# Attention scores: each head's q and k rows in a row tile of their own, jobs of two heads over three bank pairs

### Which function is being tuned?

```python
q = (x @ Wq.T + bq).reshape(B, T, H, D)          # B=8, T=512, H=16, D=8
k = (x @ Wk.T + bk).reshape(B, T, H, D)
v = (x @ Wv.T + bv).reshape(B, T, H, D)
scores = jnp.einsum('bqhd,bkhd->bhqk', q, k) * attn_scale[0]
scores = jnp.where(mask[None, None], -jnp.inf, scores)   # inside a chunk of 64 a key after its query, and all keys of earlier chunks
attn = jax.nn.softmax(scores, axis=-1)
out = jnp.einsum('bhqk,bkhd->bqhd', attn, v).reshape(B, T, C)
return out @ Wo.T + bo
...
x = x + _layernorm(_L0_attn_ref(_layernorm(x), ...))
x = x + _layernorm(_L0_ffn_ref(_layernorm(x), ...))
```

### What was edited?

Each head gets 32 partitions (a row tile) of one tensor `qk`: 24 rows of q or k, two rows for the shift, and zeros. The rows are put in order by writing q and k to a DRAM tensor and reading a group back with one transfer. A score product of a head now contracts over its 24 (or 26) rows alone. Both kinds of scores go in jobs of two heads, one bank for each head, over three pairs of banks that both kinds use in turn; a group has six jobs of either kind. The mask matmul opens the sum, in four column tiles where a values product stands ahead of it, and the product is added to it. q goes through the array along with the shift rows, and ScalarE writes all 128 partitions back to `qk`. `pt` has two halves, for even and odd groups, with the exponentials of the last two key tiles side by side.

```diff
-ROWS = 3 * HG * D
-ROWS_SHIFTED = ROWS + 2 * HG
...
-
-
-
-USES = ["xT", "q", "k", "oproj", "v", "xfT", "logits"]
+SLOT = 32
+ROWS = 3 * D
+ROWS_SHIFTED = ROWS + 2
+
+
+NR = 6
+
+
+def pair_of_scores(r):
+
+    return 2 * r % 3
+
+
+def pair_of_scores_T(r):
+
+    return (2 * r + 1) % 3
+
+
+PT_TILE = (8, 8, 4, 0)
+PT_AT = (256, 0, 128, 0)
+
+USES = ["xT", "sh0", "q", "k", "sh1", "oproj", "v", "sh2", "xfT", "logits", "sh3"]
 TAIL = ("oproj", "xfT", "logits")
 STAGE = ("xT", "q", "k", "v")
 FIRST_USES = [u for u in USES if u not in TAIL]
...
-        km = sb("km", [P, G, HG, T], F32R)
-        qd = sb("qd", [P, G, T], F32R)
+        pt = sb("pt", [P, 2, 3 * HG, T])
+        qk = sb("qk", [P, G, 2, T], F32R)
+        qk_kept = nc.dram_tensor("qk_kept", [H, SLOT, 2, T], F32, kind="Internal").ap()
+        ident_r = sb("ident_r", [P, P], F32R)
+        qrows_r = sb("qrows_r", [P, P], F32R)
...
-        ps_a = [ctx.enter_context(nc.psum_tensor(f"ps_a{i}", [P, 1024], F32)) for i in range(2)]
-        ps_b = [ctx.enter_context(nc.psum_tensor(f"ps_b{i}", [P, 512], F32)) for i in range(2)]
+        ps_a = [ctx.enter_context(nc.psum_tensor(f"ps_a{i}", [P, 1024], F32)) for i in range(3)]
+        ps_b = [ps_a[2][:, 512 * i:512 * i + 512] for i in range(2)]
...
+            def write_q(s, number):
+
+                sp.wait_ge(misc_evacuated, number + 1)
+                carry_wait()
...
+                pairs = qk_kept[:, 0:2 * D, 0, :].rearrange("h (d i) t -> h d i t", i=2)
+                sp.dma_start(pairs, qk_split[:, 0, :, :].bitcast(F32)).then_inc(qk_written, 16)
+                sp.dma_start(qk_kept[:, 2 * D:ROWS, 0, :], qk_split[:, 0, 0, :].bitcast(F32)).then_inc(qk_written, 16)
...
+            def write_k(number):
...
+                pairs = qk_kept[:, 0:2 * D, 1, :].rearrange("h (d i) t -> h d i t", i=2)
+                sp.dma_start(pairs, qk_split[:, 1, 0, :].bitcast(F32).unsqueeze(1).broadcast_to([P, 2, T])
+                             ).then_inc(qk_written, 16)
+                sp.dma_start(qk_kept[:, 2 * D:ROWS, 1, :], qk_split[:, 1, 1, :].bitcast(F32)).then_inc(qk_written, 16)
+
+            def read_group(s, g):
+
+                if not (isinstance(s, int) and s == 0):
+                    sp.wait_ge(st_ready, s * (G * NR) + (NR * (g + 1) - G * NR))
+                    carry_wait()
+                sp.wait_ge(qk_written, s * 64 + 96)
+                carry_wait()
+                sp.dma_start(qk[:, g, :, :].bitcast(F32),
+                             qk_kept[HG * g:HG * (g + 1), :, :, :].rearrange("j r w t -> (j r) w t")
+                             ).then_inc(qk_in[g], 16)
+
+            write_q(0, use_number(None, "q"))
...
+            def scores(b, g, u, pair, in_columns=False):
+
+                t, heads = u // 2, (2 * (u % 2), 2 * (u % 2) + 1)
+                banks = [ps_a[pair][:, T * i:T * i + T] for i in range(2)]
+                spans = [(t, 0)] if t < 2 else [(2, 0), (3, 2 * P)]
+                for bank in banks:
+                    diag = bank[:, 0:P] if t < 2 else bank.rearrange("p (s x) -> p s x", s=2)[:, :, 0:P]
+                    mask = mask_bf[:, :] if t < 2 else mask_bf[:, :].unsqueeze(1).broadcast_to([P, 2, P])
+                    if in_columns:
+                        for c in range(0, P, 32):
+                            nc.tensor.matmul(diag[c:c + 32], ident_bf[:, c:c + 32], mask, start=True, stop=False,
+                                             skip_group_check=True)
+                    else:
+                        nc.tensor.matmul(diag, ident_bf[:, :], mask, start=True, stop=False, skip_group_check=True)
                 if u == 0:
-                    pe.wait_ge(kq_in[g], b * (16 * GROUP_DMAS) + 16 * GROUP_DMAS)
-                width = T - P * t
-                pitch = 512 if width > 256 else width
-                a = ps_a[u % 2]
...
+                for t, at in spans:
+                    for j, bank in zip(heads, banks):
+                        rows = slice(SLOT * j, SLOT * j + ROWS)
+                        last = nc.tensor.matmul(bank[:, at:at + T - P * t], qk[rows, g, 0, P * t:P * t + P],
+                                                qk[rows, g, 1, P * t:T], start=False, stop=True,
+                                                skip_group_check=True)
                 last.then_inc(scores_ready, 1)
 
...
+            def shift_rows(b, g, number):
+
+
+                bank = claim_misc(number)
+                nc.tensor.matmul(bank, qrows_r[:, :], qk[:, g, 0, :], start=True, stop=False)
+                pe.wait_ge(shift_split, b * G + (g + 1))
                 for t in range(NT):
-                    last = nc.tensor.transpose(ps_b[0][0:2 * HG, P * t:P * t + P], shift[:, t, :], ident)
-                last.then_inc(shift_in_psum, 1)
-
...
+            def scores_T(b, g, r):
+
+                claim_for_scores_T(b, g, r)
+                heads = (2 * (r % 2), 2 * (r % 2) + 1)
+                spans = [(3, 0)] if r < 2 else [(2, 0)] if r < 4 else [(1, 0), (0, 2 * P)]
+                for k, at in spans:
+                    width = P * (k + 1)
+                    for i, j in enumerate(heads):
+                        rows = slice(SLOT * j, SLOT * j + ROWS_SHIFTED)
+                        bank = ps_a[pair_of_scores_T(r)][:, T * i:T * i + T]
+                        last = nc.tensor.matmul(bank[:, at:at + width], qk[rows, g, 1, P * k:P * k + P],
+                                                qk[rows, g, 0, 0:width], start=True, stop=True)
                 last.then_inc(st_ready, 1)
 
...
+                    for r in range(NR):
+                        in_columns = False
+                        if tail or g:
+                            if r == 1:
+                                values(*before, 3)
+                            if r == 3:
+                                values(*before, 2)
+                            if r == 4:
+                                values(*before, 1)
+                                values(*before, 0)
+                            in_columns = r in (1, 3, 4)
...
+                        if r == 5 and follower(b, g, stage):
+                            shift_rows(*follower(b, g, stage), use(f"sh{g}"))
+                        ahead = scores_ahead_of(b, g, stage, r)
+                        if ahead:
+                            claim_for_scores(b, g, r)
+                            scores(*ahead, pair_of_scores(r), in_columns)
+                        if r == 0:
+                            pe.wait_ge(misc_evacuated, shifted(g) + 1)
+                        scores_T(b, g, r)
...
+            def place_shift(g, number):
+
+                act.wait_ge(misc_ready, number + 1)
+                nc.scalar.activation(qk[:, g, 0, :], ps_m[:, :], ACT.Identity).then_inc(misc_evacuated, 1)
+
+            def exponentials(b, g, r):
+
                 n = b * G + g
...
+                if r == 0 and not (isinstance(n, int) and n < 2):
+
+                    act.wait_ge(pv_done, n * NT - NT)
+                act.wait_ge(st_ready, n * NR + (r + 1))
+                k = (3, 3, 2, 2, 1, 1)[r]
+                width = P * (k + 1) if k > 1 else 3 * P
+                h = 2 * (r % 2)
+                src = ps_a[pair_of_scores_T(r)][:, :].rearrange("p (h q) -> p h q", q=T)[:, :, 0:width]
+                to = slice(PT_TILE[k] + h, PT_TILE[k] + h + 2)
+                nc.scalar.activation(pt[:, g % 2, to, PT_AT[k]:PT_AT[k] + width], src, ACT.Exp
                                      ).then_inc(exps_done, 1)
 
...
-            def maxima(b, g, u):
-                t, heads = MAX_UNITS[u]
+            def maxima(b, g, u, pair):
                 n = b * G + g
                 if u == 0 and not (isinstance(n, int) and n < 2):
...
-                nc.vector.tensor_reduce(negmax[:, g % 2, t, heads[0]:heads[0] + len(heads)], src, AX.X, ALU.max,
-                                        negate=True).then_inc(maxes_done, 1)
+                dve.wait_ge(scores_ready, n * NR + (u + 1))
+                h = 2 * (u % 2)
+                banks = ps_a[pair][:, :].rearrange("p (h k) -> p h k", k=T)
+                for t, at in [(u // 2, 0)] if u < 4 else [(2, 0), (3, 2 * P)]:
+                    last = nc.vector.tensor_reduce(negmax[:, g % 2, t, h:h + 2], banks[:, :, at:at + T - P * t], AX.X,
+                                                   ALU.max, negate=True)
+                last.then_inc(maxes_done, 1)
 
...
             def mask_exponentials(b, g, upper):
 
                 n = b * G + g
...
-                                            ).then_inc(masks_done, 1)
-                    pool.wait_ge(masks_done, n * 6 + ((0 if upper else 3) + part + 1))
+                count = n * 8 + (0 if upper else 3)
+                for diag in ([pt[:, g % 2, 0:2 * HG, 3 * P:T]] if upper else
+                             [pt[:, g % 2, 2 * HG:, P:2 * P], pt[:, g % 2, 2 * HG:, 2 * P:3 * P]]):
+                    for part in range(2):
```

(121 more changed lines are left out.)

380 lines of the change are left out of this document (121 added, 259 removed).

### Where does the old version spend its time?

How to read it: one execution, slowest core, us unless ns; L and a number is a source line. 1 busy time by engine, 2 the same in 40 slices (tenths; PEclk the granted TensorE clock), 3 DMA queues, 4 the chain that set the end, 5 groups by cost and what they waited for, 6 DMA issues and landing times.

```text
span 636.6 us, 12182 instructions
## 1 busy us (share of the span) xinstructions
PE 570.9 (90%) x3466; PEld 365.3 (57%) x3466; DVE 462.7 (73%) x894; ACT 359.3 (56%) x642; POOL 306.4 (48%) x449
## 2 busy tenths in 40 slices
PE   3588999999999999999999998868998879999993
PEld 2254555555555555555555554435876568888882
DVE  3776666866876876877866767895687987667764
ACT  3056676666667567567567665635547344555451
POOL 5714444534634634634633543543564446555653
PEclk9679999989999999999989999969999989999998
DMA  8420322322332332322322324011102011011001
GB/s 255 116 38 19 84 59 65 85 79 69 83 83 69 82 79 72 84 71 79 83 65 76 87 59 155 34 50 55 33 2 82 0 51 47 3 50 49 8 9 33
DMA packets 29934, 41.45 MB, mean 65 GB/s; under 512 B 7345, under 2 KB 12113, under 8 KB 29777
## 3 DMA queue, kind: packets, MB, share of 16 engines
q1 hardware_dynamic: 29904, 41.11, 24.3%
HBM read 13.56 MB, written 14.94 MB: 45 GB/s over the span
## 4 chain that ended last, share of the span: by engine, by line
PE 56%; DVE 17%; issue 9%; ACT 7%; POOL 5%; DMA 2%; SPq 2%; ACTq 0%; DVEq 0%; POOLq 0%
PE ps_b L526 10%; PE ps_o L542 10%; PE ps_a L493 8%; PE ps_a L453 4%; PE ps_a L455 4%; PE ps_a L454 4%; DVE negmax L989 3%; PE ps_a L496 3%; DVE after L951 3%; DVE bst L941 2%; ACT pt L799 2%; PE ps_o L453 2%; PE ps_o L454 2%; POOL rstd L1304 2%; PE ps_o L455 2%
## 5 line engine op out<-in xcount | busy, mean ns | idle before, releaser
L799 ACT ACTIVATE pt<-ps_b 128x512 f32<-128x512 f32 (+1 forms) x352 | 190.5, 558 | 121.6 <-PE ps_b L526 117.1
L989 DVE TENSOR_REDUCE negmax<-ps_a 128x2 f32<-128x1024 f32 (+2 forms) x192 | 197.1, 1041 | 55.1 <-PE ps_a L496 53.0
L526 PE MATMUL ps_b<-qd,km 104*128 104x256 f32 (+3 forms) x512 | 167.3, 388 | 9.1 <-ACT pt L799 4.5
L1427 POOL TENSOR_TENSOR km<-pt,km 128x512 fp32r<-128x512 f32 x72 | 93.4, 1297 | 85.4 <-ACT km L889 84.3
L526 PEld LDWEIGHTS ps_b<-qd,km 104*128 104x128 f32 x512 | 84.6, 195 | 80.2 <-ACT pt L799 39.4
L493 PE MATMUL ps_a<-km,qd 96*128 96x512 f32 (+1 forms) x352 | 115.5, 403 | 15.1 <-DVE negmax L989 8.0
L1327 POOL TENSOR_SCALAR_AFFINE_SELECT pt<-pt 64x512 f32<-64x512 f32 x128 | 88.2, 689 | 69.8 <-ACT pt L799 49.5
L542 PE MATMUL ps_o<-pt,vaug 128*32 128x512 f32 (+3 forms) x1024 | 96.8, 452 | 2.6 <-POOL pt L1332 2.6
L882 ACT ACTIVATE pt<-ps_a,b13c 128x512 f32<-128x512 f32 x72 | 49.2, 685 | 61.4 <-PE ps_a L455 60.5
L493 PEld LDWEIGHTS ps_a<-km,qd 96*128 96x128 f32 x352 | 63.3, 199 | 22.0 <-DVE negmax L989 12.1
L1222 DVE SCALAR_TENSOR_TENSOR pt<-ps_a,b13c,pt 128x512 f32<-128x512 f32 x64 | 47.8, 747 | 37.3 <-PE ps_b L664 27.2
(11 more groups left out here) (143 smaller groups left out, 755.0 us busy)
## 6 DMA issues: line engine op xcount, KB each, us to landing
o_kept<-o_raw SPq DMA_DIRECT2D x32, 256.0 KB, 2.0
qd<-qk_split SPq DMA_DIRECT2D x32, 128.0 KB
km<-qk_split SPq DMA_DIRECT2D x128, 32.0 KB
qd<-qk_split SPq DMA_DIRECT2D x32, 64.0 KB
km<-qk_split SPq DMA_DIRECT2D x128, 16.0 KB
oT_in<-o_kept SPq DMA_DIRECT2D x8, 256.0 KB, 3.4
after<-inv_kept SPq DMA_DIRECT2D x8, 256.0 KB, 3.2
xfT_kept<-xfs_hi SPq DMA_DIRECT2D x8, 256.0 KB, 2.1
```

Of the source, the lines that this page charges most:

```text
L526: last = nc.tensor.matmul(bank[:, i * width:i * width + width], km[0:ROWS_SHIFTED, g, j, P * k:P * k + P], qd[0:ROWS_SHIFTED, g, 0:width], ...
L799: nc.scalar.activation(pt[:, k, heads[0]:heads[0] + len(heads), T - width:T], src, ACT.Exp).then_inc(exps_done, 1)
L989: nc.vector.tensor_reduce(negmax[:, g % 2, t, heads[0]:heads[0] + len(heads)], src, AX.X, ALU.max, negate=True).then_inc(maxes_done, 1)
L1427: nc.gpsimd.tensor_tensor(h_lo[p % 3], hbuf[p % 3], h_hi[p % 3].bitcast(F32), ALU.subtract).then_inc(h_split, 1)
```

### How fast was the old version?

| what | value |
|---|---|
| median of three runs | 639.17 us (638.99 to 648.81) |
| the profiled execution | 638.62 us, its span 636.6 us |
| TensorE, matmul | 570.9 us busy, 90% of the span |
| TensorE, weight load | 365.3 us, 57% |
| VectorE | 462.7 us, 73% |
| ScalarE | 359.3 us, 56% |
| GpSimd | 306.4 us, 48% |
| mean granted clock of TensorE | 0.961 |

### What happened to the run time?

Slower: a run takes 3.5% more time than it did.

The changed kernel took 665.63 us (median of five runs, 657.68 to 667.47); the kernel before took 640.32 us beside it. The ratio is 1.0353, with a 95% interval of 1.0307 to 1.0398: slower. The profiled execution took 657.68 us.

What follows compares the result with a forecast made beforehand. TensorE's instruction order was taken as the bound: 12.0 us a group, less 2.2, plus 0.5, gave 10.3; 0.4 of stalls made 10.7. 32 times 1.3 us saved 42 us, giving 597 us (572 to 632).

Steps and rivals of the forecast that it cites:

- 32 groups each 1.3 us shorter: Attention stage: each of 32 head groups takes 10.7 us in place of 12.0 us, 42 us in all.
- the case for a slower kernel: Row tiles do not overlap, clock falls as TensorE waits on the pairs; 12.7 us a group, 661 us; chance 0.13.
- the sum of 10.7 us a group: Predicted time of a head group: TensorE's part 10.3 us, plus 0.4 us of stalls through normalisation.
- 32 loads of 195 ns a group: Weight loads of the two score products on TensorE, claimed to stay: 6.2 us a group.
- 2.2 us saved by the overlap: Score products of two heads side by side: half of the at best 4.4 us a group counted as saved.
- 0.5 us more for the shift: Extra cost a group because q is now copied through the array: about 0.5 us.
- five fewer starts: ScalarE's exponentials: five starts a group fewer, about 0.17 us each; ScalarE was not expected to bound.
- off the path: Staging q and k through DRAM was claimed to lie a batch ahead; no time was counted for it.
- The further stalls of TensorE, through normalisation: Three pairs leave VectorE and ScalarE one filled job ahead, so normalisation stalls TensorE at times: 0.4 us a group.

### Why was the prediction wrong?

I forecast 597 us, as 32 groups each 1.3 us shorter. It came out at 665.6 us, 3.5% slower than before.

The main cause is the granted clock, and what lowers it is the row-tiled score products. In the changed kernel the clock was 0.81 to 0.84 on average in place of 0.96, at the lower level for about four tenths of the attention stage. When the score products of the changed kernel were contracted over all 128 rows, with the jobs, the banks and the transfers kept, the clock was 0.97 and the time 649.1 us: faster than with row tiles, although no two products ran side by side any more. When the score products of the kernel before were cut to 32 rows, with the order of the work kept, the clock fell to 0.64 to 0.67 and the time rose to 887 to 923 us. There TensorE never waited between 100 and 600 us, and for whole stretches of 50 us it was busy for 50.00 us at a clock of 0.50. So the clock can be lost without idle time.

The Trainium skill, page "TensorE: Matmul & The Clock Gate", section "What's actually happening", says that the clock is throttled by default and that activity releases it; its section "HAM oscillation — how this bites in real kernels" looks for the cause of a fall in TensorE's waits. The two levels agree with the trace (1.00 and 0.50). That waits are needed does not agree: with products of 32 rows the clock was at 0.50 with no wait at all, and with all 128 rows it stayed at 0.97 although TensorE waited 10.3 us in 300 for the rows from DRAM, as long as with row tiles (10.9 us).

Three results say how far this goes. Few rows don't always lower the clock: in the kernel with products of 32 rows it was 1.00 from 506 to 536 us, over the same products. A low clock doesn't need few rows: of 26 executions of the kernel before, one took 880.4 us at 0.571 with nothing altered. And a matmul added to each job of the changed kernel didn't raise the clock with all 128 rows in use (0.70 to 0.81), nor with 32 (0.75 to 0.79).

The steps one by one:

- The step that failed is a silent one: that all 32 groups would run at the clock of the kernel before, which stood at 1.00 in the stretch that I read. I took a falling clock only as a result of TensorE waiting for the pairs of banks, in the case for a slower kernel, and the sum of 10.7 us a group has no term for it. The fourth group of a batch took 11.14 us at a clock of 0.85 and 13.78 us at 0.63, with TensorE idle for 0.25 us in both.
- TensorE's own work at the full clock was judged rightly in sum. I counted on 10.7 us a group; the first groups of six batches ran at 1.00 and took 9.6 to 10.4 us (12.0 in most batches before). Two products side by side take 0.50 us where two in turn took 0.64 us, and their weight loads overlap as well (512 of 224 ns in 51.9 us), where I let 32 loads of 195 ns a group stand (the kernel before had 27). The terms of that sum, 2.2 us saved by the overlap and 0.5 us more for the shift, were not measured one by one. ScalarE saved the 0.85 us a group that five fewer starts promised. The page "TensorEngine Tiling (Array Packing)" of the Trainium skill, section "Key Properties", says that tiles work in parallel, and the trace agrees.
- That writing q and k to DRAM and reading them back lies a batch ahead and is off the path was wrong too. The rows of the next batch are needed about 9 us after k is split, and the write and the read take 4.8 and 3.8 us to land, one after the other. TensorE waited five times in 300 us, 2.2 us each on average. With the reads made independent of the batch's writes and issued early, the kernel took 653.6 us, so this cost about 12 us of the 25; the clock rose a little with it, to 0.85, so the 12 us are not the wait alone.
- The further stalls of TensorE, through normalisation, were put at 0.4 us a group. Its waits for VectorE's maxima came to 11.9 us in 300 us, or 0.5 us a group; they had been 6.9 us, or 0.3.
- The case for a slower kernel (row tiles don't overlap, the clock falls as TensorE waits on the pairs, 12.7 us a group) had nearly the right time, 661 us, and half of the mechanism. The clock did fall, to 0.73 in one stretch, but row tiles do overlap, and the fall needs no wait on the pairs. That the time came near is luck.

The two costs are not simply added. With all rows and the late read kept, 649.1 us is still 1.6% above the kernel before: its second and third groups take 12.73 and 13.65 us in place of 11.44 and 11.70 us, where the read from DRAM and the maxima stop TensorE, and its fourth takes 11.66 in place of 12.96 us. No run joined all rows with the early read.

Open is which property of the row-tiled products lowers the clock: the few rows in use, the row-tile form as such, or the many changes between it and full-array matmuls. Each of the two decisive runs altered them together. Zeros in the rows don't lower it by themselves: three quarters of the rows of `km` were zeros for each head in the kernel before, at 0.96. In the run with 32 rows `km` was all zeros for two of the four heads, and that was not tested apart.

### What carries over to other kernels?

Before packing short contractions into row tiles, ask what the rest of the stretch asks of the array: here products on 24 to 26 rows took 1.5 us off a group at the full clock (11.67 us with all rows, 10.21 us with row tiles) and lost more, because for four tenths of the attention stage the clock halved for everything, untouched matmuls too. Read the granted clock by stretches as the first thing after a change to TensorE's shapes; a matmul whose code is unchanged and whose mean has grown (452 to 559 ns) says the same. And a contraction padded with zero rows, which looks like waste, can go with a clock that stays up: the 96 rows of the kernel before, 72 of them zero for each head, ran at 0.96.

### What did the runs show of the hardware?

The clock went down to 0.50 and stayed there for whole stretches of 50 us in which TensorE was marked busy without a break, in the kernel before with its score products cut to 32 rows as well as in the changed kernel with an added matmul in each job. More work did not bring it up: an added matmul of 512 columns and 128 rows in each of 192 jobs took the kernel from 665.6 to between 788 and 887 us. It did come back under load as well: with the products of 32 rows the clock rose to 1.00 at about 505 us, with TensorE marked busy throughout. What brought it back is not known.

A change between full-array and row-tiled matmuls costs time of its own. In the changed kernel the first product starts 0.22 us after the start of the two mask matmuls, with all 128 rows 0.09 us after it (timelines of the two kernels, changed kernel first):

```profile
241.36 0.29 PE L521 MATMUL ps_a<-mask_bf,ident_bf 128*128 128x128 bf16 x2
241.58 0.44 PE L527 MATMUL ps_a<-qk 24*128 24x384 f32 x2
```

```profile
222.59 0.29 PE L521 MATMUL ps_a<-mask_bf,ident_bf 128*128 128x128 bf16 x2
222.68 0.60 PE L527 MATMUL ps_a<-qk 128*128 128x384 f32 x2
```

The page "TensorEngine Tiling (Array Packing)" of the Trainium skill, section "Key Properties", says that a change of tiling mode drains TensorE; these 0.13 us agree with it, and so do the 0.43 us from the start of an added full-array matmul of 512 columns to that of the row-tiled product behind it, where one full-array matmul of 512 columns starts 0.24 us after another in the same trace.
